# Second attention kept on chip: transposed projections, doubled head rows and f32r parts

## What was changed

The bf16 parts, their transposes and the DRAM round trip of the second attention go. K and q come out of the projection transposed (weights stationary, normed tokens moving), and each of a head's 16 dimensions twice, so a head has 32 rows and four heads fill 128. Rows 0 to 15 of the key buffer `K_FULL` hold the high (f32r) part and rows 16 to 31 the rest; `Q_HIGH` holds the query's f32r part on both halves, `Q_LOW` its rest. A second key buffer `K_ONES` and `Q_MAX` take the low query part and the negated maximum. The maximum's scores are two f32r products on 32 rows per unit, and the transposed scores are two f32r products per head and tile. Exponentials are taken for two heads and two tiles at once. The work is one list of pieces in one order for all engines; its first half is placed between the four `down` tiles of the feed-forward's last chunk, and the normalisation of its first four tiles moves into `gate_up`. The doubled weights are loaded with 8 DMAs during the first attention.

```diff
+def attention_b_plan():
+    def pairs(g, units):
+        return [("S", g, n) for n in units[::2]]
+    def keys(c, g):
+        return [("K", c, g), ("Q", c, g)]
+    beside_down = keys(0, 0) + keys(0, 1) + [("D", 0, 0)] + keys(0, 2) + [("N", 0, 4)] + pairs(0, EARLY_MB)
+    beside_down += [("D", 0, 1), ("V", 0, 0), ("V", 0, 1), ("X", 0, 4)] + keys(0, 3)
+    beside_down += [("N", 0, 5), ("D", 0, 2), ("V", 0, 2), ("X", 0, 5)] + pairs(1, EARLY_MB) + [("N", 0, 6), ("D", 0, 3), ("X", 0, 6)]
+    rest = [("V", 0, 3)] + pairs(2, EARLY_MB) + [("N", 0, 7), ("X", 0, 7)] + keys(1, 0) + pairs(3, EARLY_MB)
+    late = [pairs(g, LATE_MB) for g in range(GROUPS_B)]
+    rest += late[0][:1] + keys(1, 1) + late[0][1:] + [("G", 0, 0)] + late[1][:1] + [("M", 0, 0)]
...
+    for g in range(GROUPS_B):
+        more = (late[g + 1][1:] if g + 1 < GROUPS_B else [])
+        for j in range(pieces):
+            rest.append(("T", g, j))
...
-            def attention_b(s, q):                      # SyncE: stores and loads
-                store(range(UNITS_B.index(("q", 0)) + 1))
-                load_queries(0, ab.early)
-                load_keys(0, 0, 1, ab.early)
...
+                def load_twice(k, kind):
+                    src = w_qkv_b_in[k * P:(k + 1) * P, kind * DIM:(kind + 1) * DIM].rearrange("p (h d) -> p h d", d=DB)
+                    for half in range(2):
+                        sp.dma_start(w_qk_b[:, k, kind, :, half * DB:(half + 1) * DB], src).then_inc(s_in.wb, 16)
...
+                def keys(c, g):                         # TensorE
+                    wait(pe, q.xnT_ready, CHUNK * (c + 1))
+                    for k in range(KC):
+                        last = nc.tensor.matmul(PS[:, BANKS_B["K", c, g][0], :], twice(k, 1, g),
+                                                xnT_b[c][:, k, :], start=(k == 0), stop=(k == KC - 1))
+                    last.then_inc(q.k_ready, 1)
...
+                def keys(c, g):                         # VectorE
+                    nc.vector.tensor_scalar(k_low, src, lower[:, 0:1], bias_low[:, g:g + 1],
+                                            ALU.mult, ALU.add).then_inc(q.k_low, 1)
+                    dve.wait_ge(q.k_low, i + 1)
+                    nc.vector.scalar_tensor_tensor(out=K_FULL[c][:, g, :], in0=src, scalar=bias_cols[:, 1, g:g + 1],
+                                                   in1=w_piece[:, :], op0=ALU.add,
+                                                   op1=ALU.subtract).then_inc(q.k_full, 1)
...
-                        nc.tensor.matmul(PS[:, bank, :], QT_B[:, g, h, o * P:(o + 1) * P],
-                                         KT_B[:, half, g, h, :], start=True, stop=True).then_inc(s.s_ready, 1)
+                    for low, queries in enumerate((Q_HIGH, Q_LOW)):
+                        for i in range(2):
...
+                            last = nc.tensor.matmul(PS[:, BANKS_B["S", g, first][i], :],
+                                                    queries[rows_of(h), g, o * P:(o + 1) * P],
+                                                    K_FULL[half][rows_of(h), g, :], start=(low == 0), stop=(low == 1))
...
+                    for j in (2 * pair, 2 * pair + 1):
+                        at, off = j % 2 * OWN, j * OWN_ROWS
+                        keys_at = slice(j % CHUNK * P, (j % CHUNK + 1) * P)
+                        for keys, queries in ((K_FULL, Q_HIGH), (K_ONES, Q_MAX)):
+                            for i in range(2):
+                                rows = rows_of(h0 + i)
+                                nc.tensor.matmul(PS[:, bank + i, at + off:at + OWN], keys[j // CHUNK][rows, g, keys_at],
+                                                 queries[rows, g, off:OWN], start=keys is K_FULL, stop=False)
+                        for i in range(2):
+                            last = nc.tensor.matmul(PS[:, bank + i, at + off:at + off + OWN_ROWS], ident_b[:, :],
+                                                    mask_cols[:, :], start=False, stop=True)
...
-                        transpose_tile(q, 0, own=True)
-                        transpose_tile(q, 1, own=True)
+                        transpose_tile_b(q, CHUNK - 1)
+                        return lambda u: down(chunks - 1, [u])
```

More of the change, by code:

```diff
@@ L172 @@
 UNITS_MB = [(o, half, h) for o in range(OWN_TILES) for half in range(o + 1) for h in range(HG)]
[L174 to L179, removed]
@@ L180 @@
-FIRST_MB = GROUPS_B * len(EARLY_MB) + AHEAD * len(LATE_MB)
-def bank_mb(k):
-    return ((4, 5, 2, 3)[k % 4], k - 3) if k < FIRST_MB else (4 + k % 2, k - 1)
+EARLY_MB = [n for n, (o, _, _) in enumerate(UNITS_MB) if o == 0]
+LATE_MB = [n for n, (o, _, _) in enumerate(UNITS_MB) if o > 0]
+J_PAIRS = TILES // 2
+def attention_b_plan():
[9 more added lines that the diff above has]
+    rest += late[0][:1] + keys(1, 1) + late[0][1:] + [("G", 0, 0)] + late[1][:1] + [("M", 0, 0)]
+    extra = {(0, 0): keys(1, 2), (0, 1): [("V", 0, 4), ("V", 0, 5)], (0, 3): [("V", 0, 6), ("V", 0, 7)], (0, 5): keys(1, 3),
+             (1, 4): [("R", 0, 0)], (1, 6): [("R", 0, 1)]}
+    pieces = 2 * J_PAIRS
+    for g in range(GROUPS_B):
+        more = (late[g + 1][1:] if g + 1 < GROUPS_B else [])
+        for j in range(pieces):
+            rest.append(("T", g, j))
+            rest += extra.get((g, j), [])
+            before, j2 = divmod(g * pieces + j - 3, pieces)
+            if before >= 0 and j2 % 2 == 0:
+                rest.append(("W", before, j2 // 2))
+            if more and j % 2 == 0:
+                rest.append(more.pop(0))
+                if not more:
+                    rest.append(("G", 0, g + 1))
+            if j == 1 and g > 0:
+                rest.append(("C", 0, g - 1))
+            if j == 3 and g > 0:
+                rest.append(("O", 0, g - 1))
+            if j == 7 and g + 1 < GROUPS_B:
+                rest += late[g + 2][:1] if g + 2 < GROUPS_B else []
+                rest.append(("M", 0, g + 1))
+    g = GROUPS_B - 1
+    rest += [("W", g, J_PAIRS - 1), ("C", 0, g), ("O", 0, g)]
+    return beside_down, rest
@@ new lines, with banks_b @@
+BESIDE_DOWN, PLAN_B = attention_b_plan()
+FIRST_X = [("X", 0, t) for t in range(CHUNK)]
+ORDER_B = FIRST_X + BESIDE_DOWN + PLAN_B
+SCORES_B = {(g, n + i): 2 * k + i for k, (g, n) in enumerate([p[1:] for p in ORDER_B if p[0] == "S"]) for i in range(2)}
+def banks_b():
+    banks, before, user = {}, {}, {}
+    at, ring = 0, (0, 1)
+    for piece in ORDER_B:
+        if piece[0] in "XKQVRSMO":
+            n = 2 if piece[0] == "S" else 1
+            banks[piece] = [ring[(at + i) % len(ring)] for i in range(n)]
+            at += n
+            before[piece] = [user.get(b) for b in banks[piece]]
+            user.update({b: piece for b in banks[piece]})
+        if piece == FIRST_X[-1]:
+            at, ring = 2, tuple(range(6))
+        if piece == ("M", 0, 0):
+            at, ring = 0, (4, 5, 7)
+            before["T"] = [user[b] for b in range(HG)]
+    return banks, before
@@ L189, in wait @@
+BANKS_B, BEFORE_B = banks_b()
 def wait(eng, sem, value):
@@ L325, in heads_a, with released, free_banks @@
             return buffer[:, u % 2, 0:NQK_A].rearrange("p (h d) -> p h d", d=DA)
[L327 to L331, removed]
+        def released(piece):
+            what, a, b = piece
+            if what == "X":
+                return [(qb.xnT_ready, b + 1), (qb.own_T_ready, b + 1)]
+            if what == "K":
+                return [(qb.k_full, a * GROUPS_B + b + 1), (qb.k_ones, a * GROUPS_B + b + 1)]
+            if what == "Q":
+                return [(qb.q_low, a * GROUPS_B + b + 1)]
+            if what == "V":
+                return [(qb.v_read, b + 1)]
+            if what == "R":
+                return [(qb.own_x_copied, b + 1)]
+            if what == "M":
+                return [(ab.q_max, b + 1)]
+            return [(ab.normed, b + 1)]
+        def free_banks(pe, piece):
+            for i, last in enumerate(BEFORE_B[piece]):
+                if last is None:
+                    bank = BANKS_B[piece][i]
+                    if bank < 2:
+                        pe.wait_ge(FFN[0].x_low, KC * CHUNKS)
+                    elif bank < 6:
+                        pe.wait_ge(FFN[0].h_ready, MC * CHUNKS)
+                    else:
+                        pe.wait_ge(FFN[0].x_added, TILES)
+                elif last[0] == "S":
+                    unit = BANKS_B[last].index(BANKS_B[piece][i])
+                    pe.wait_ge(ab.s_reduced, SCORES_B[last[1], last[2] + unit] + 1)
+                else:
+                    for sem, value in released(last):
+                        pe.wait_ge(sem, value)
         @block.sync
@@ L684, in attention_b @@
-                copy_mT(0)
-                for g in range(GROUPS_B):
-                    for j in range(TILES):
-                        off = j * OWN_ROWS
-                        wait(act, s.pv_done, TILES * g + j - 2)
-                        wait(act, s.st_ready, TILES * g + j + 1)
```

(166 more changed lines are left out.)

485 lines of the change are left out of this document (199 added, 286 removed).

## The computation

```python
x = x + attn_a(_layernorm(x), wq, wk, wv, wo)             # 32 heads of 8, 8 kv heads, rope, causal
x = x + ffn(_layernorm(x), w_gate_up, w_down)             # silu(gate) * up, 256 -> 1024 -> 256
x = x + attn_b(_layernorm(x), Wq, bq, Wk, bk, Wv, bv, Wo, bo)
x = x + ffn(_layernorm(x), w_gate_up, w_down)

def attn_b(X, Wq, bq, Wk, bk, Wv, bv, Wo, bo):            # X: (2, 1024, 256), H = 16 heads of 16
    Q = (X @ Wq.T + bq).reshape(B, S, H, 16) * scale      # scale = 16 ** -0.25
    K = (X @ Wk.T + bk).reshape(B, S, H, 16) * scale
    V = (X @ Wv.T + bv).reshape(B, S, H, 16)
    scores = where(causal, einsum('bqhd,bkhd->bhqk', Q, K), -inf)
    out = einsum('bhqk,bkhd->bqhd', softmax(scores), V).reshape(B, S, D)
    return out @ Wo.T + bo
```

## Baseline

| what | value |
|---|---|
| time, median of 3 | 553.9 us (552.96 to 553.99) |
| the profiled execution's own time | 554.62 us |
| its span (slowest core, core 2) | 552.9 us; the cores from 544.2 to 552.9 us |
| busy | PE 81%, PEld 42%, DVE 64%, ACT 51%, POOL 16% of the span |
| DMA packets | 27,659, of them 14,560 under 512 B; 19.75 MB |

### Profiler output for the unedited kernel

One profiled execution on the slowest core, in us unless ns is written; L12 is line 12 of the kernel. 1 busy time (PEld: TensorE's weight loads), 2 busy tenths in 40 slices (PEclk: granted clock), 3 DMA queues, 4 the chain that ended last, 5 costly groups with the idle time before them and its releaser, 6 DMA issues.

```text
span 552.9 us, 8761 instructions; the slowest of 8 cores (544.2 to 552.9 us)
## 1 busy us (share of the span) xinstructions
PE 445.7 (81%) x3042; PEld 232.8 (42%) x3072; DVE 353.8 (64%) x1111; ACT 279.3 (51%) x423; POOL 88.2 (16%) x104
## 2 busy tenths in 40 slices
PE   0866868999999999999989998999764342488778
PEld 0432322333333333334324677889432100155577
DVE  3686879998989999999803465354555454453133
ACT  2572324566757676666776462161778201065532
POOL 9300110231414141404021000000500000000000
PEclk9895679999999999999999999999889566598879
DMA  7233101020101020110000000000014251000000
GB/s 189 74 92 102 52 21 32 7 72 5 60 20 56 21 53 26 39 38 4 0 3 1 1 1 0 1 1 1 15 43 92 82 111 67 21 3 3 1 2 19
DMA packets 27659, 19.75 MB, mean 36 GB/s; under 512 B 14560, under 2 KB 25696, under 8 KB 27424
## 3 DMA queue, kind: packets, MB, share of 16 engines
q1 hardware_dynamic: 26304, 18.74, 12.3%
q10 hardware_dynamic: 1312, 0.46, 0.3%
HBM read 14.65 MB, written 4.33 MB: 34 GB/s over the span
## 4 chain that ended last, share of the span: by engine, by line
PE 54%; DVE 17%; ACT 9%; DMA 9%; issue 8%; SPq 3%; ACTq 0%; DVEq 0%
PE PS L1329 15%; PE PS L1236 11%; PE PS L1203 8%; PE PS L1220 8%; DVE mx L861 5%; DMA KT_B<-scratch_k 4%; DVE masked L855 3%; DVE parts L749 2%; ACT parts L558 2%; PE PS L1458 2%; DMA w_qkv_a<-in_w_qkv_a 2%; PE PS L1446 2%; SPq L418 2%; PE PS L1244 2%; ACT attn_mem L562 1%
## 5 line engine op out<-in xcount | busy, mean ns | idle before, releaser
L613 ACT ACTIVATE work<-PS 128x1024 f32<-128x1024 f32 (+1 forms) x192 | 146.9, 811 | 84.6 <-PE PS L1220 83.4
L855 DVE CUSTOM_DVE_ANT_0 masked<-PS,mask_wide 128x128 bf16<-128x128 f32 (+3 forms) x256 | 112.8, 485 | 14.8 <-PE PS L1203 13.2
L1203 PE MATMUL PS<-KT,QT 96*128 96x512 bf16 (+3 forms) x384 | 111.2, 350 | 7.7 <-DVE mx L861 3.1
L1220 PE MATMUL PS<-QT,KT 128*128 128x512 bf16 (+3 forms) x360 | 87.9, 330 | 5.2 <-DMA QT<-mT 2.0
L861 DVE TENSOR_REDUCE mx<-PS 128x1 f32<-128x512 f32 x128 | 83.0, 684 | 7.8 <-PE PS L1203 7.2
L1236 PE MATMUL PS<-work,V 128*32 128x512 f32 (+3 forms) x768 | 82.8, 504 | 0.6 <-POOL work L513 0.2
L513 POOL TENSOR_SCALAR_AFFINE_SELECT work<-work 128x512 f32<-128x512 f32 x64 | 40.7, 635 | 224.3 <-ACT work L613 224.3
L1203 PEld LDWEIGHTS PS<-KT,QT 96*128 96x128 bf16 x384 | 32.5, 100 | 89.2 <-DVE mx L855 39.0
L1220 PEld LDWEIGHTS PS<-QT,KT 128*128 128x128 bf16 x384 | 35.3, 100 | 31.1 <-ACT work L613 7.0
L1432 PE MATMUL PS<-KT_B,QT_B 128*128 128x512 bf16 x42 | 19.4, 556 | 25.4 <-DMA KT_B<-scratch_k 24.3
L1329 PE MATMUL PS<-xnT_high,w_high 128*128 128x512 f32 (+1 forms) x96 | 35.9, 374 | 0.9 <-DVE xnT_low L803 0.6
(11 more groups left out here) (130 smaller groups left out, 691.3 us busy)
## 6 DMA issues: line engine op xcount, KB each, us to landing
scratch_a<-attn_mem SPq DMA_DIRECT2D x4, 512.0 KB, 3.3
w_piece<-in_w_gate_up SPq DMA_DIRECT2D x8, 256.0 KB, 2.5
QT<-scratch_a SPq DMA_DIRECT2D x16, 96.0 KB
scratch_k<-attn_mem SPq DMA_DIRECT2D x8, 192.0 KB, 3.6
KT_B<-scratch_k SPq DMA_DIRECT2D x2, 576.0 KB
x<-in_x SPq DMA_DIRECT2D x2, 512.0 KB, 8.9
QT<-scratch_a SPq DMA_DIRECT2D x16, 64.0 KB
w_piece<-in_w_down SPq DMA_DIRECT2D x4, 256.0 KB, 2.7
```

Of the source, the lines that this page charges most:

```text
L613: nc.scalar.activation(PT[:, step % 3, 2 * half:2 * half + 2, off:NT], PS[:, 2 * half:2 * half + 2, off:NT], ACT.Exp, scale=SCALE_A).then_ ...
L855: last = nc.vector.tensor_tensor_reduce(out=masked[:, (len(UNITS) * g + n) % 2, x0 * w:(x0 + 1) * w], in0=PS[:, bank, x0 * w:(x0 + 1) * w] ...
L1203: last = nc.tensor.matmul(dst, QT[0:MAX_ROW, g % 3, i // CHUNK, h, i % CHUNK * P:(i % CHUNK + 1) * P], KT[0:MAX_ROW, g, k0:k0 + w], start= ...
L1220: last = nc.tensor.matmul(PS[:, h, off:NT], KT[:, g, j * P:(j + 1) * P], QT[:, g % 3, c, h, off:NT], start=True, stop=True)
```

## Expected

Hand-offs, no engine, were taken to limit the old kernel; about 115 us of mostly TensorE work, perhaps 15 less, plus 8 to 12 of waits, would end attention near 481 us instead of 523: about 511 us, range 497 to 525.

## Timing with the edit

The edit cost 1.6% of the run time.

The changed kernel takes 563.4 us (median; 561.0 to 564.0) against 553.9 us before, beside it on the same chip: a ratio of 1.0165, with a 95% interval of 1.0133 to 1.0198. It is slower, and the forecast was 511 us.

What follows compares the result with a forecast made beforehand.

Steps and rivals of the forecast that it cites:

- the hand-offs: After the last down tile: the parts chain and DRAM round trip, the first 90 of 137 us, would all go.
- The sum of TensorE's work: From 374 us, with down's 11.6 us in it: about 115 us, before perhaps 15 us off for overlapping heads.
- products side by side: Second attention: heads on separate 32-row groups may overlap, taking perhaps 15 us off TensorE's sum.
- Four key products: Second attention's keys: 32 halves of float32 matmuls of 512 columns, 0.43 us each, 14 us in all.
- The maximum's scores: Second attention: 96 f32r products at 0.235 us per 512 columns, 22 us.
- A transposed product: Transposed scores: 256 short f32r products at about 0.12 us or a little less, with 128 mask products about 35 us.
- The adding up: From 374 us to the second attention's end: 107 us, so it ends near 481 us instead of 523.
- The clock under which that sum is run: TensorE's new work from 374 us: priced from measured product times such as 0.43 and 0.235 us, no granted clock stated.
- The waits: VectorE binds only in places, chiefly before the first transposed scores; such waits were put at 8 to 12 us.
- The way to the other side: f32r under 256 columns four times slower, none overlap, weight loads delay first attention: near 560 us; slower had chance 0.03.
- the old chain: Old kernel, 430 to 475 us: TensorE busy only 14.5 of 45 us, at a granted clock of 0.50 to 0.61.

## Afterwards

### Why the prediction was wrong

- **That the hand-offs would go: right.** The forecast said that the 90 us after the last `down` tile, the chain of parts and the reload from DRAM, would give way to work of TensorE. Transposed scores start at 432.9 us where they started at 481.9 us, 49 us earlier.
- **The sum of TensorE's work: about right at full clock, though not term by term.** It was put at 115 us less 15 us for products side by side, 100 us in all. From 374 to 528 us TensorE is busy for 135.9 us: 32.3 us at full clock, 21.4 us at 0.75, 18.0 us at 0.90 and 64.2 us at 0.50. At full clock that would be about 100 us, an estimate. Four key products were put at 4 x 0.43 us and take 1.72 us. The maximum's scores were put at 22 us, one f32r product of 512 columns at 0.235 us; a piece of four takes 0.66 us at full clock since two run side by side, 16 us for 24 pieces. A transposed product was put at 0.12 us or less; four take 0.32 to 0.38 us at full clock, side by side, and two mask products behind them 0.15 us, some 32 us for all 64 times. So the two kinds of scores come to about 48 us, an estimate, where 57 less 15 us were put, and that the total agrees is in part luck.
- **The adding up: a few us short.** The terms as listed, 100 us and 8 to 12 us of waits, make 108 to 112 us, where 107 was used; they give a time of 513 to 517 us and not 511.
- **The clock under which that sum is run: wrong, and this is the step that failed.** All durations were taken from rows at full clock and charged to a stretch of new products without asking what clock those would be granted. The main cause of the slowdown is that the score products on 32 of the array's 128 rows do not hold TensorE's clock up: from 460 to 528 us it is 0.50 on seven cores and 0.52 on one, while TensorE shows busy in 64.2 of 68.3 us, and the kernel before, with its score products on 128 rows, had 0.90 to 0.96 in the same work. With every score product on 128 rows, same number, format and columns, the clock stays at 1.00 through two groups and the kernel takes 546.3 us; with the same products on 32 rows, also one after the other, it is 0.50 on all cores from 480 us on and the kernel takes 600.0 us. A single product takes as long on 32 rows as on 128 at the same clock (medians of 410 and 415 ns, mostly at 0.50). For the kernel as changed, an estimate: pieces in that stretch take 1.7 to 1.85 times what they take in the first group (0.62 against 0.36 us, 1.15 against 0.66 us, 1.76 against 0.95 us), so 64.2 us of work would be about 36 us at full clock. That is 28 us, and 563.4 less 28 is about 535 us, faster than before by 3%. No run had 32-row products at full clock throughout, so this price itself is not measured; within one run, with only the transposed scores on 128 rows, a core whose clock came back in part (0.78) took 85 us from the first transposed score to the last and one whose clock did not (0.50) took 108 us.
- **The waits: mis-sized.** Forecast 8 to 12 us. The kernel after has TensorE idle for 1.7 of the 34 us from 374 us, 12.6 of the next 34, and 4.1 of the last 68: about 18 us, most of it before the first transposed scores, as said. The clock, 0.75 from 408 to 442 us and 0.90 from there to 460 us, costs there too, about 7 us by the same estimate. So the attention ended 47 us later than forecast: about 28 and 7 us are the clock, 6 to 10 us the waits, 1 to 5 us the adding up. With the two score units moved behind the addition of the maximum and that one piece earlier, so that TensorE has no pause between groups on the slowest core, the kernel took 557.4 us, 6 us less.
- **The way to the other side that was named did not happen.** It was f32r products under 256 columns at the rate of float32, none of them overlapping, and loads that hold up the first attention, for about 560 us. The time came close to that figure for another reason. The columns do not behave so: at half clock a pair of 256-column products takes 0.21 us, which is 256 columns at 1.2 GHz, two at once. The first attention was hardly held up: the feed-forward behind it starts at 309.7 to 316.0 us on the eight cores, where it started at 308.6 to 313.1 us, 1 us later on average. What made the kernel slower, the clock, was in no sentence on the other side; the low clock was named only in the old chain, as something that goes with it.
- **What is ruled out.** Pauses: without them the clock fell at about 465 us with TensorE busy throughout. The f32r format: in bf16 the clock was 0.50 as well, although the kernel came to 545.9 us, with shorter weight loads. The doubled product: without one of the two, the clock was 0.50 to 0.55 and the time 551.3 us. Two products side by side: run singly on 32 rows the clock was still 0.50. Not separated from the rows are the values: the products on 128 rows add up four heads, and the exponentials behind them were scaled down. The kernel before had true scores on 128 rows, in bf16, and a clock of 0.90 to 0.96, which speaks against the values but does not settle it. Open is also how much of the work must be on 128 rows: with only the transposed scores on them the cores differed, and one added product of 512 columns on 128 rows per piece left the clock near 0.50 and the time at 586.9 us.

The Trainium skill, "TensorE: Matmul & The Clock Gate", Part 1, says that the throttled state is the default and that activity releases it. Here the clock stayed at 0.50 with TensorE busy in 55.0 of 55 us of one run's profile; where one would read that activity as the busy time of the profile, the measurement decides against it. The same page of the Trainium skill, "Why this matters for your kernels", advises slicing small contractions onto separate row groups, since one product on 32 rows takes as long as one on 128 and the gain is in running several at once. The runs agree on both, with 410 against 415 ns and a gain of 37 us at half clock, and show beside them the loss of clock.

### What to carry to other kernels

When a change replaces products on the whole array by products on some of its rows, price it at half the clock as well as at full, and read the granted clock of the stretch, not the busy share, before trusting the sum. A packing of heads onto 32 rows each pays only if what it saves is more than the clock takes back; here plain products on 128 rows without any packing were 17 us faster. That run added up four heads, so it prices the time and gives no usable result; a version with right scores on 128 rows was not run. Where the maximum gates the next group, put what computes it ahead of work for later groups on the same in-order engine.

### What was not expected of the hardware

- Granted clock went with rows and not with busy time: 0.50 with TensorE busy in 55.0 of 55 us (score products on 32 rows), 1.00 with it busy in 18.1 of 20 us (128 rows), a pause between groups included in the second.
- With only the transposed scores on 128 rows, the cores of one run differed by 29 us, 547.9 to 577.0 us, with mean clocks of 0.922 and 0.866. What decides on which core the clock comes back is not shown.
- The weight loads of the short f32r products took 282 and 329 ns (medians) on 32 rows and at mostly half clock, where those in bf16 took 98 and 110 ns; the kernel in bf16 was 17 us shorter.
